# Block-diagonal keys moved from GpSimd to VectorE, and a wait for masks moved behind the norm, in three cross-attentions

## The chip, the cores and the metric

The kernel runs on one core of one Trainium2 chip. Its time is the device time of one execution in microseconds, the median over the runs. Beside the runs stands one execution taken by the hardware profiler. The engines are named as the profile has them: PE is TensorE (PEld its loads of the stationary operand), DVE is VectorE, ACT is ScalarE, POOL is GpSimd, SP is SyncE. PSUM is the accumulator memory (the tensor `banks`), SBUF the working memory.

## The reference

Four layers, each a cross-attention and then a feed-forward block, each of the eight steps as `x = x + step(layernorm(x))`. `x` is 4 x 512 x 128 and the context is 4 x 77 x 128, all in float32. L0, L2 and L3 are the three plain cross-attentions; they all have this form:

```
xn = layernorm(x)                       # L3: a second layernorm with gain and shift
q  = heads(xn @ Wq + bq) * scale        # L0, L2: 16 heads of 8; L3: 8 heads of 64, no biases
k, v = heads(ctx @ Wk + bk), heads(ctx @ Wv + bv)
s  = q @ k.T                            # L2: + mask * -1e9; L3: barred keys to -inf
x  = x + softmax(s) @ v @ Wo + bo
```

L1's attention (a latent one) and the four feed-forward blocks are other functions, which the change leaves alone.

## The kernel before

The residual `c.resid` stays in SBUF as 16 tiles of 128 tokens by 128 features (four tiles to a batch). The eight steps run one after another. Each is one block with an instruction stream for each engine, ordered by semaphores written out by hand, and ends with a barrier of all engines (`retire`). Nothing of a block is loaded before the barrier ahead of it.

`cross_attention` is called for L0, L2 and L3. FB is the number of 128-wide blocks of heads: 1 for L0 and L2, 4 for L3. The opening of the block goes like this.

- **SyncE** issues the loads of the four weights (L350) and, in L2 and L3, of the masks (L352).
- **TensorE** waits for all four weights, makes keys and values of all batches (L390, L396), and then runs `Norm.tensor` (L243): it transposes the normalised tiles, batch by batch, 0, 1, 2, 3, four tiles each. Behind that it waits for the block-diagonal keys (L476) and for the first normalised batch, and issues the query product (L403) and the scores of the first four tiles (L414 in L0 and L2, L417 in L3).
- **ScalarE** evicts the keys with their bias into `kT` (L495; in L3 in four pieces, L499, followed by the values, L502), and then runs `Norm.scalar`: the square root of the variance (L248), its own half of the staging (L260, batches 1 and 3), and the evictions of the transposed batches into `normT` (L265, with gain and shift L267).
- **VectorE** waits for the masks (L553), and in L3 makes `barred` from them (L555). Then comes `Norm.vector`: 16 statistics (L197), small operations of 16 elements (L201 to L208), the reciprocal, the bias (L219), and two rounds of staging (L225): batch 0, and once TensorE has transposed it, batch 2. The two rounds use the same buffer. Behind the norm it adds the bias to the values (L561, L0 and L2) and waits for the first scores, from which it takes the softmax (L574 or L577 for masks, L582, L583).
- **GpSimd** clears `v_all` (L357), and then makes the block-diagonal keys (L363): for each batch and each of the FB blocks one product of `kT`, repeated over the heads, with a matrix of zeros and ones that tells which feature belongs to which head. In L0 and L2 that is 4 products of 128 x 1232 elements, in L3 16 of 128 x 154. Then it waits for the last normalised batch and adds the output bias to the residual (L368), and later divides the softmax (L376).

The semaphore `kdiag_ready` counts the products, `kT_ready` the evictions of keys, `turned` the transposed batches, `ready` the evicted ones.

Of the kernel before, what the change touches and what calls it, by code (L numbers as in the profile page):

```python
# [19 lines left out]
ALU = mybir.AluOpType  # L20
# [3 lines left out]
P = 128  # L24
BATCH, SEQ, KEYS = 4, 512, 77
# [77 lines left out]
def bcast(ap, dims):  # L103

    for i, d in enumerate(dims):
        if d is not None:
            ap = ap.unsqueeze(i + 1)
    shape = [ap.shape[0]] + [s if d is None else d for d, s in zip(dims, ap.shape[1:])]
    return ap.broadcast_to(shape)
# [56 lines left out]
class Norm:  # L166
# [24 lines left out]
            self.high, self.low = (c.sb(ctx, f"{tag}_norm_{n}", [P, TILES * P], F32R) for n in ("high", "low"))  # L191
            self.parted = c.sem(f"{tag}_norm_parted")

    def vector(self, dve, parts=BATCH):
        c, step = self.c, InOrder(dve, self.order)
        for n in range(TILES):
            last = dve.bn_stats(self.stats[:, n, :], c.resid[:, n, :])  # L197
        step(last)
        me, mo = self.stats[:, :, 1], self.stats[:, :, 4]
        half, gap, spread = (self.work[:, i, :] for i in range(3))  # L200
        dve.tensor_tensor(half, me, mo, ALU.add)  # L201
        dve.tensor_tensor(spread, self.stats[:, :, 2], self.stats[:, :, 5], ALU.add)
        step(dve.tensor_tensor(gap, me, mo, ALU.subtract))
        dve.tensor_scalar(self.mean[:], half, 0.5, None, ALU.mult)
        step(dve.tensor_tensor(gap, gap, gap, ALU.mult))
        step(dve.tensor_scalar(spread, spread, 1.0 / P, None, ALU.mult))
        step(dve.scalar_tensor_tensor(out=self.var[:], in0=gap, scalar=0.25, in1=spread, op0=ALU.mult, op1=ALU.add))
        dve.tensor_scalar(gap, self.var[:], NORM_EPS, None, ALU.add).then_inc(self.var_ready, 1)  # L208
        dve.wait_ge(self.std_ready, 1)
        step(dve.reciprocal(self.rstd[:], self.std[:]))  # L210
        if self.inner_eps is not None:
            step(dve.tensor_tensor(half, self.var[:], self.rstd[:], ALU.mult))
            step(dve.tensor_tensor(half, half, self.rstd[:], ALU.mult))
            dve.tensor_scalar(spread, half, self.inner_eps, None, ALU.add).then_inc(self.var_ready, 1)
            dve.wait_ge(self.std_ready, 2)
            step(dve.reciprocal(half, self.std2[:]))
            step(dve.tensor_tensor(self.scale[:], half, self.rstd[:], ALU.mult))
        scale = self.rstd if self.inner_eps is None else self.scale
        dve.scalar_tensor_tensor(out=self.bias[:], in0=self.mean[:], scalar=-1.0, in1=scale[:], op0=ALU.mult, op1=ALU.mult).then_inc(self.scaled, 1)  # L219
        for b in range(0, BATCH, HALVES):  # L220
            if b >= HALVES:
                dve.wait_ge(self.turned, b - HALVES + 1)
            for t in range(TPB):
                n = b * TPB + t
                last = dve.tensor_scalar(self.stage[:, 0, t, :], c.resid[:, n, :], self.mean[:, n:n + 1], scale[:, n:n + 1], ALU.subtract, ALU.mult)  # L225
            last.then_inc(self.staged[0], 1)
        self.step = step
        for b in range(parts if self.split else 0):
            self.part(dve, b)
# [52 lines left out]
def cross_attention(c, tag, H, D, score_scale, mask, **norm_args):  # L282
# [14 lines left out]
    FB = H * D // P  # L297
    HB = H // FB
    GROUP = 4
# [4 lines left out]
    with ExitStack() as ctx:  # L304
# [3 lines left out]
        kT = c.sb(ctx, f"{tag}_kT", [P, FB, BATCH * KEYS])  # L308

        kdiag = c.sb(ctx, f"{tag}_kdiag", [P, BATCH, FB, HB, KEYS])  # L310
# [9 lines left out]
        norm = Norm(c, ctx, tag, banks=3 if FB == 1 else 2, **norm_args)  # L320
        w_in, mask_in, order, prepared, bias_added = (c.sem(f"{tag}_{n}") for n in ("w_in", "mask_in", "order", "prepared", "bias_added"))
        k_done, kT_ready, kdiag_ready, v_done, v_clear, v_ready, v_placed = (c.sem(f"{tag}_{n}") for n in (
            "k_done", "kT_ready", "kdiag_ready", "v_done", "v_clear", "v_ready", "v_placed"))
# [22 lines left out]
        with nc.Block() as block:  # L346
            @block.sync
            def _(sp):
                for sb, name in ((wk, "wk"), (wv, "wv"), (wq, "wq"), (wo, "wo")):
                    sp.dma_start(sb[:], c.dram[f"{tag}_{name}"]).then_inc(w_in, 16)  # L350
                if mask is not None:
                    sp.dma_start((masks if keep is None else keep)[:], c.dram[f"{tag}_mask"]).then_inc(mask_in, 16)  # L352

            @block.gpsimd
            def _(pool):
                if biased:
                    pool.memset(v_all[:], 0.0).then_inc(v_clear, 1)  # L357

                member = c.head16[:].rearrange("p (a g) -> p g a", g=GROUP) if FB == 1 else c.pairsum[:, 0:P:D].unsqueeze(1)
                for j in range(FB):  # L360
                    pool.wait_ge(kT_ready, j + 1)
                    for b in range(BATCH):
                        pool.tensor_tensor(kdiag[:, b, j].rearrange("p (g a) k -> p g a k", g=member.shape[1]),  # L363
                                           bcast(kT[:, j, b * KEYS:(b + 1) * KEYS], list(member.shape[1:]) + [None]),
                                           bcast(member, [None, None, KEYS]), ALU.mult).then_inc(kdiag_ready, 1)
                if biased:
                    norm.wait(pool)
                    pool.tensor_tensor(c.resid[:], c.resid[:], bcast(c.row(f"{tag}_bo"), [TILES, None]), ALU.add).then_inc(bias_added, 1)  # L368

                def divide(n, i):  # L370

                    for x in range(2):
                        pool.wait_ge(summed, n * 2 + x + 1)
                        half = slice(x * HALF, (x + 1) * HALF)
                        grid = prob[:, i % PROBS, :].rearrange("p (h k) -> p h k", h=H)[:, half]
                        pool.tensor_tensor(grid, grid, bcast(rsum[:, i % PROBS, half], [None, KEYS]), ALU.mult).then_inc(normed, 1)  # L376

                for n in range(2):
                    divide(n, n)
                with pool.Fori(0, BATCH - 1) as b:  # L380
                    for i in range(TPB):
                        divide(b * TPB + i + 2, i + 2)
                for n in range(TILES - TPB + 2, TILES):
                    divide(n, n)
# [164 lines left out]
            def _(dve):  # L549
                if biased:  # L550
                    dve.tensor_scalar(bq[:], c.vec(f"{tag}_bq"), score_scale, None, ALU.mult).then_inc(prepared, 1)
                if mask is not None:
                    dve.wait_ge(mask_in, 16)  # L553
                if mask == "barred":
                    dve.tensor_scalar(barred[:], keep[:], -1.0, 1e38, ALU.add, ALU.mult).then_inc(prepared, 1)  # L555
                norm.vector(dve)
                if biased:
                    dve.wait_ge(v_clear, 1)
                    dve.wait_ge(v_done, BATCH)
# [1566 lines left out]
```

## Time and profile before

| | |
|---|---|
| median of 3 runs | 2141.24 us (2137.2 to 2142.53) |
| profiled execution, its own time | 2141.22 us |
| its span, first to last instruction | 2138.4 us |
| mean granted clock of TensorE | 0.944 of full speed |
| busy: PE, DVE, ACT, POOL | 1886.9, 1249.9, 845.3, 708.8 us |

Busy times are sums over the whole span. A stretch is read from the timeline, where each row gives start, length, engine, line, operation, output and inputs, the number of instructions, and in brackets how long the engine stood idle ahead of them and what released it. The granted clock is given as a share of 2.4 GHz; it has two levels, 1.00 (2.4 GHz) and 0.50 (1.2 GHz).

### The profile page before, as it was taken

To read this page: it belongs to the slowest core of one execution; us is meant where nothing else is said; L and a number is where in the kernel's file an instruction comes from. 1 tells how busy PE (TensorE), PEld (TensorE's weight loads), DVE (VectorE), ACT (ScalarE), POOL (GpSimd) and SP (SyncE) were. 2 spreads that over 40 slices of the span, in tenths; PEclk is the share of its full clock that TensorE was granted. 3 is DMA by queue.
4 is the path that set the end of the run, shared out by engine and by line. 5 is a ranking of instruction groups with operands and counts; after the bars stand their busy time and mean duration, and the time that the engine had idled before them with its cause. 6 is when DMAs were issued, how large, how long until landed. Compare 5 with 4: busy or idle time off the path is not lost. (4 is left out here: it accounts for less than half of the span.)

```text
span 2138.4 us, 33394 instructions
## 1 busy us (share of the span) xinstructions
PE 1886.9 (88%) x12232; PEld 1327.0 (62%) x12232; DVE 1249.9 (58%) x2557; ACT 845.3 (40%) x1266; POOL 708.8 (33%) x587
## 2 busy tenths in 40 slices
PE   4886999779999999999978999779689999879798
PEld 2555999734444444444436888635357789847697
DVE  5766111376666666666645444479789965457433
ACT  2453444355555555555543222245400120055443
POOL 3331111057666666666650111133301302022000
PEclk7997999889999999999997999979889999979899
DMA  1000000100000000000000000000000100000000
GB/s 40 1 0 21 21 20 20 40 0 1 1 1 1 1 1 1 1 1 1 1 21 1 20 19 19 18 1 0 26 10 20 34 16 15 14 7 0 16 20 30
DMA packets 16595, 25.82 MB, mean 12 GB/s; under 512 B 2812, under 2 KB 10265, under 8 KB 16230
## 3 DMA queue, kind: packets, MB, share of 16 engines
q1 hardware_dynamic: 16022, 24.16, 3.7%
q8 instruction: 68, 1.11, 0.2%
q14 instruction: 41, 0.34, 0.1%
q10 hardware_dynamic: 464, 0.20, 0.0%
HBM read 23.31 MB, written 1.05 MB: 11 GB/s over the span
## 5 line engine op out<-in xcount | busy, mean ns | idle before, releaser
L1309 POOL TENSOR_TENSOR sb_L_total<-sb_L_total,sb_L_probT 128x512 f32<-128x512 f32 (+1 forms) x192 | 265.9, 1406 | 71.7 <-ACT sb_L_probT L1592 45.3
L1643 DVE TENSOR_REDUCE sb_L_top_tok<-banks 128x2 f32<-128x1024 f32 x128 | 156.0, 1221 | 39.6 <-PE banks L1401 39.6
L376 POOL TENSOR_TENSOR sb_L_prob<-sb_L_prob,sb_L_rsum 128x616 f32<-128x616 f32 (+1 forms) x96 | 98.1, 1043 | 229.6 <-DVE sb_L_rsum L592 229.6
L1592 ACT ACTIVATE sb_L_probT<-banks 128x1024 f32<-128x1024 f32 x128 | 130.5, 1019 | 103.3 <-PE banks L1434 103.3
L1952 DVE SCALAR_TENSOR_TENSOR sb_L2f_hid<-banks,sb_L2f_weight,sb_L2f_hid 128x512 f32<-128x512 f32 x192 | 134.5, 744 | 3.4 <-PE banks L88 1.9
L1444 PE MATMUL banks<-sb_L_probT,sb_L_v 128*64 128x512 f32 x512 | 136.1, 608 | 0.2 <-DVE sb_L_mixedT L1688 0.2
L1072 DVE SCALAR_TENSOR_TENSOR sb_resid<-banks,sb_L0f_weight,sb_resid 128x128 f32<-128x128 f32 x128 | 35.9, 344 | 164.2 <-PE banks L992 163.8
L1044 ACT ACTIVATE sb_L0f_hidden<-banks,sb_L0f_b 128x512 f32<-128x512 f32 x128 | 87.5, 688 | 112.1 <-PE banks L88 110.7
L1306 POOL TENSOR_TENSOR sb_L_total<-sb_L_probT 128x512 f32<-128x512 f32 x64 | 80.4, 1279 | 129.3 <-ACT sb_L_probT L1592 129.3
L518 ACT ACTIVATE sb_L_probT<-banks 77x512 f32<-77x512 f32 x160 | 89.7, 589 | 80.7 <-PE banks L428 80.7
L1041 ACT ACTIVATE sb_L1f_gate<-banks 112x512 f32<-112x512 f32 x96 | 57.3, 597 | 162.2 <-PE banks L88 162.2
L992 PEld LDWEIGHTS banks<-sb_L0f_w,sb_L0f_hidden 128*128 128x128 f32 x1024 | 119.2, 192 | 2.8
L992 PE MATMUL banks<-sb_L0f_w,sb_L0f_hidden 128*128 128x128 f32 x1024 | 119.4, 275 | 0.0
L2024 DVE SCALAR_TENSOR_TENSOR sb_resid<-banks,sb_L2f_weight,sb_resid 128x128 f32<-128x128 f32 x192 | 67.4, 351 | 69.2 <-PE banks L88 50.1
L414 PE MATMUL banks<-sb_L_kdiag,sb_L_qT 128*128 (+2 forms) x192 | 87.6, 599 | 17.5 <-DVE sb_L_prob L583 9.0
L992 PEld LDWEIGHTS banks<-sb_L1f_w,sb_L1f_hidden 112*128 112x128 f32 x768 | 92.0, 194 | 5.9 <-DVEq L1102 2.8
L992 PE MATMUL banks<-sb_L1f_w,sb_L1f_hidden 112*128 112x128 f32 x768 | 92.4, 278 | 2.4 <-DVEq L1102 2.4
L1086 DVE TENSOR_TENSOR sb_L1f_hidden<-sb_L1f_gate,banks 112x512 f32<-112x512 f32 x96 | 65.8, 687 | 49.0 <-PE banks L88 47.0
L428 PE MATMUL banks<-sb_ident,sb_L_prob 128*77 128x128 f32 x640 | 93.1, 280 | 0.0
L86 PE MATMUL banks<-sb_L2f_w_high,sb_L2f_norm_low 128*128 128x512 f32 x192 | 81.6, 425 | 9.8 <-DVE sb_L2f_hid L1952 9.7
L86 PE MATMUL banks<-sb_L2f_w_high,sb_L2f_hidT_low 128*128 128x384 f32 x256 | 86.2, 337 | 1.7 <-DVEq L2015 1.7
L87 PE MATMUL banks<-sb_L2f_w_low,sb_L2f_hidT_high 128*128 128x384 f32 x256 | 86.1, 336 | 0.0
(448 smaller groups left out, 4520.4 us busy)
## 6 DMA issues: line engine op xcount, KB each, us to landing
sb_L2f_w<-L2f_w SPq DMA_DIRECT2D x12, 256.0 KB, 2.7
sb_L2f_w<-L2f_w SPq DMA_DIRECT2D x4, 768.0 KB, 4.9
sb_L1f_w<-L1f_gu SPq DMA_DIRECT2D x8, 336.0 KB, 3.0
sb_L0f_w<-L0f_w SPq DMA_DIRECT2D x8, 259.0 KB, 2.8
sb_L0f_w<-L0f_w SPq DMA_DIRECT2D x8, 256.0 KB, 2.9
sb_L1f_w<-L1f_dn SPq DMA_DIRECT2D x8, 168.0 KB, 3.0
sb_L3f_w<-L3f_w SPq DMA_DIRECT2D x9, 129.0 KB, 2.1
sb_L3f_w<-L3f_w SPq DMA_DIRECT2D x9, 128.0 KB, 2.1
```

Source lines behind the costliest of these rows:

```text
L86: pe.matmul(out, sl, mh, start=start, stop=False)
L376: pool.tensor_tensor(grid, grid, bcast(rsum[:, i % PROBS, half], [None, KEYS]), ALU.mult).then_inc(normed, 1)
L414: last = pe.matmul(flat[:, a:e], qT[:, 0, t:t + P], keys.rearrange("p b j h k -> p (b j h k)")[:, a:e], start=True, stop=True)
L428: last = pe.transpose(ps[0:KEYS, TURN + g % 2, a * P:(a + 1) * P], prob[:, i, h * KEYS:(h + 1) * KEYS], c.ident[:])
L518: act.activation(probT[:, g * GROUP:(g + 1) * GROUP, :].rearrange("k h t -> k (h t)"), ps[0:KEYS, TURN + g % 2, :], ACT.Copy).then_inc(tur ...
L992: last = pe.matmul(ps[:, YBANK + b % 2, t * P:(t + 1) * P], hid[:, b % 2, f, t * P:(t + 1) * P], w2[:, u, f, :], start=(f == 0), stop=(f = ...
L1044: act.activation(hid[:, b % 2, f, :], ps[0:R, slot, :], func, bias=bias).then_inc(hid_ready, 1)
L1309: pool.tensor_tensor(sums[rows], sums[rows], probT[rows, k, h], ALU.add).then_inc(added[h], 1)
L1444: last = pe.matmul(O[HEAD[h]], v[:, turn % 2, k, HEAD[h]], probT[:, k, h, :], start=(k == 0), stop=False)
L1592: act.activation(probT[:, k], ps[:, slot:slot + 2, :], ACT.Exp).then_inc(exped, 1)
L1643: dve.tensor_reduce(top_tok[:, :, k:k + 1].rearrange("p h k -> p (h k)"), ps[:, banks:banks + 2, :], AX.X, ALU.max).then_inc(bound_read, 1)
L1952: dve.scalar_tensor_tensor(out=hid[:, n, :], in0=ps[:, n % BANKS, :], scalar=flat[:, bass.ds(n * L + e, 1)], in1=hid[:, n, :], op0=ALU.mul ...
```

## The change

`Norm.vector` takes a function `between` and calls it behind the first round of staging (batch 0), ahead of the wait for `turned` and the second round (batch 2). `cross_attention` hands it `spread_keys`, which makes the block-diagonal keys on VectorE with the same operands and the same semaphores as before on GpSimd, whose loop is removed. The wait for `mask_in` and the line that makes `barred` stand behind the norm instead of ahead of it.

```diff
-    def vector(self, dve, parts=BATCH):
+    def vector(self, dve, parts=BATCH, between=None):
...
             last.then_inc(self.staged[0], 1)
+            if b == 0 and between is not None:
+                between()
...
             def _(pool):
-                member = c.head16[:].rearrange("p (a g) -> p g a", g=GROUP) if FB == 1 else c.pairsum[:, 0:P:D].unsqueeze(1)
-                for j in range(FB):
-                    pool.wait_ge(kT_ready, j + 1)
-                    for b in range(BATCH):
-                        pool.tensor_tensor(kdiag[:, b, j].rearrange("p (g a) k -> p g a k", g=member.shape[1]),
-                                           bcast(kT[:, j, b * KEYS:(b + 1) * KEYS], list(member.shape[1:]) + [None]),
-                                           bcast(member, [None, None, KEYS]), ALU.mult).then_inc(kdiag_ready, 1)
...
             def _(dve):
+                def spread_keys():
+                    member = c.head16[:].rearrange("p (a g) -> p g a", g=GROUP) if FB == 1 else c.pairsum[:, 0:P:D].unsqueeze(1)
+                    for j in range(FB):
+                        dve.wait_ge(kT_ready, j + 1)
+                        for b in range(BATCH):
+                            dve.tensor_tensor(kdiag[:, b, j].rearrange("p (g a) k -> p g a k", g=member.shape[1]),
+                                               bcast(kT[:, j, b * KEYS:(b + 1) * KEYS], list(member.shape[1:]) + [None]),
+                                               bcast(member, [None, None, KEYS]), ALU.mult).then_inc(kdiag_ready, 1)
+
+                norm.vector(dve, between=spread_keys)
                 if mask is not None:
                     dve.wait_ge(mask_in, 16)
                 if mask == "barred":
                     dve.tensor_scalar(barred[:], keep[:], -1.0, 1e38, ALU.add, ALU.mult).then_inc(prepared, 1)
-                norm.vector(dve)
```

## Rows read from the trace of the kernel before

**Rows 1.** Timeline of the opening of L0, and of its loop.

```profile
12.53 3.18 DVE L197 BATCH_NORM_STATS2 sb_L_stats<-sb_resid 128x6 f32<-128x128 f32 x16
...
18.08 0.21 ACT L248 ACTIVATE sb_L_std<-sb_L_work 128x16 f32<-128x16 f32 x1
18.26 8.98 POOL L363 TENSOR_TENSOR sb_L_kdiag<-sb_L_kT,sb_head 128x1232 f32<-128x1232 f32 x4 [4.04 <-ACT sb_L_kT L495]
...
18.60 1.97 DVE L219 SCALAR_TENSOR_TENSOR sb_L_bias<-sb_L_mean,sb_L_rstd 128x16 f32<-128x16 f32 x1
20.49 7.09 DVE L225 TENSOR_SCALAR sb_L_stage<-sb_resid,sb_L_mean,sb_L_rstd 128x128 f32<-128x128 f32 x4
...
27.64 1.97 PE L243 MATMUL banks<-sb_ident,sb_L_stage 128*128 128x128 f32 x8 [8.31 <-DVE sb_L_stage L225]
...
31.82 1.11 PE L243 MATMUL banks<-sb_ident,sb_L_stage 128*128 128x128 f32 x4 [0.75 <-ACT sb_L_stage L260]
...
32.73 1.92 PE L403 MATMUL banks<-sb_normT,sb_L_wq 128*128 128x512 f32 x2
...
35.49 4.46 PE L414 MATMUL banks<-sb_L_kdiag,sb_L_qT 128*128 128x512 f32 x6 [0.84 <-ACT sb_L_qT L508]
...
66.09 2.33 PE L414 MATMUL banks<-sb_L_kdiag,sb_L_qT 128*128 x6
```

**Rows 2.** Groups by line and form: busy us, mean ns, idle before.

```profile
L583 DVE TENSOR_TENSOR sb_L_prob<-sb_L_prob,sb_L_top 128x1232 f32<-128x1232 f32 x16 | 23.1, 1442 | 0.6
...
L583 DVE TENSOR_TENSOR sb_L_prob<-sb_L_prob,sb_L_top 128x616 f32<-128x616 f32 x16 | 12.8, 800 | 0.5
```

**Rows 3.** Line L225 alone, L0 and L2: ns min/median/max, first and last start.

```profile
L225 DVE TENSOR_SCALAR sb_L_stage<-sb_resid,sb_L_mean,sb_L_rstd x16: 336/340/2362, 20.5 to 1397.0; 128x128 f32<-128x128 f32 x16
```

**Rows 4.** Timeline of the opening of L2.

```profile
1383.46 1.28 ACT L248 ACT_TABLE_LOAD   x1
...
1384.18 3.19 DVE L197 BATCH_NORM_STATS2 sb_L_stats<-sb_resid 128x6 f32<-128x128 f32 x16 [6.22 <-DMA sb_L_masks<-L_mask]
...
1388.10 2.27 DVE L203 TENSOR_TENSOR sb_L_work<-sb_L_stats 128x16 f32<-128x16 f32 x1
...
1393.32 0.21 ACT L248 ACTIVATE sb_L_std<-sb_L_work 128x16 f32<-128x16 f32 x1 [8.57 <-DVE sb_L_work L208]
...
1393.95 1.11 DVE L225 TENSOR_SCALAR sb_L_stage<-sb_resid,sb_L_mean,sb_L_rstd 128x128 f32<-128x128 f32 x4
...
1400.20 1.92 PE L403 MATMUL banks<-sb_normT,sb_L_wq 128*128 128x512 f32 x2
```

**Rows 5.** Timeline of the opening of L3.

```profile
1875.16 6.47 POOL L363 TENSOR_TENSOR sb_L_kdiag<-sb_L_kT,sb_pairsum 128x154 f32<-128x154 f32 x16 [70.69 <-ACT sb_L_kT L499]
...
1882.39 0.21 ACT L248 ACTIVATE sb_L_std<-sb_L_work 128x16 f32<-128x16 f32 x1
...
1886.69 1.11 DVE L225 TENSOR_SCALAR sb_L_stage<-sb_resid,sb_L_mean,sb_L_scale 128x128 f32<-128x128 f32 x4 [1.21 <-PE banks L243]
...
1888.22 1.64 ACT L260 ACTIVATE sb_L_stage<-sb_resid,sb_L_bias,sb_L_scale 128x128 f32<-128x128 f32 x4
...
1889.91 1.11 PE L243 MATMUL banks<-sb_ident,sb_L_stage 128*128 128x128 f32 x4 [0.93 <-ACT sb_L_stage L260]
...
1890.82 4.90 PE L403 MATMUL banks<-sb_normT,sb_L_wq 128*128 128x512 f32 x8
...
1896.41 1.32 PE L417 MATMUL banks<-sb_L_kdiag,sb_L_qT 128*128 128x154 f32 x8 [0.69 <-ACT sb_L_qT L510]
...
1904.59 2.42 PE L417 MATMUL banks<-sb_L_kdiag,sb_L_qT 128*128 128x154 f32 x8 [2.20 <-DVE sb_L_prob L577]
```

**Rows 6.** Stretches: length, busy PE, PEld, DVE, ACT, POOL, granted clock, DMA share, GB/s.

```profile
33.00:36.00 3.00, 2.16 (x3) 0.57 (x3) 0.00 (x0) 1.81 (x3) 2.35 (x1) 0.50 0.00 0
...
1894.00:1897.00 3.00, 2.31 (x8) 0.89 (x7) 0.00 (x0) 2.36 (x4) 0.00 (x0) 1.00 0.00 0
1904.00:1908.00 4.00, 3.41 (x10) 2.81 (x11) 3.73 (x8) 0.72 (x1) 1.84 (x4) 0.50 0.00 0
```

## The prediction

> **What bounds the kernel now.** I read the table by engine first (TensorE is busy for most of the span, so only a stretch in which it stands still can give much), and then the timeline of the opening of each of the three attentions, because the diff touches nothing else. In an opening TensorE goes through a fixed order: key and value products, transposes of the four normalised batches, then the query product, then scores. The query product stands behind all four transposes (the loop of Norm.tensor comes first in the program), and batch 2 is transposed only when VectorE has staged it. So I take the start of the first query product (L403) as the finish line of the opening: 32.73, 1400.20 and 1890.82 us [rows 1, 4, 5]. What comes behind it (query eviction, scores, softmax) has the same order before and after, and the next block begins behind a barrier of all engines, so a shift of that line should reach the end of the span.
>
> In L0 the reader is to see GpSimd's four key products, 8.98 us from 18.26, and VectorE's bias row and first staging round beside them: 1.97 us and 7.09 us, where the same four tiles take 1.11 us in L2 once GpSimd is done [rows 1, 4]. By line, a staged tile has a median of 340 ns and a longest of 2362 ns, which is the length of a GpSimd product (8.98 / 4 = 2.25) [rows 1, 3]. TensorE stands idle for 8.31 us in front of the transposes and names this staging. In L2 VectorE waits 6.22 us for the masks ahead of its first statistics, which pushes its small operations into GpSimd's products: one of 16 elements takes 2.27 us [rows 4]. In L3 VectorE waits for its masks in the same place, but there the square root of the norm, on ScalarE, begins only at 1882.39 behind ScalarE's evictions of keys and values, and GpSimd's sixteen short products (6.47 us from 1875.16) are over by then [rows 5].
>
> **The price of the products on VectorE.** No key product ran on VectorE. The nearest rows are the subtraction of the softmax, also a product-like operation of two SBUF tensors of which one is broadcast: 1442 ns for 1232 elements and 800 ns for 616 [rows 2]. That is 1.042 ns for each element and 158 ns fixed, so 319 ns for the 154 elements of L3. Independent instructions overlap a little: four staged tiles of 340 ns take 1.11 us, which is 83 ns less for each [rows 3, 4]. So I take 1.36 us for a long product, 5.44 us for four, and 0.236 us for a short one, 3.78 us for sixteen. Bounds: without the overlap 5.77 and 5.10 us; at the far end GpSimd's own times, 8.98 and 6.47 us; below, nothing in these rows lets the same elements go faster than 5.44, and I allow 5.1 and, for short ones, 2.6 (the elements alone at 1.042 ns, without anything fixed).
>
> **L0.** With GpSimd idle, the chain from the square root to the first staged tile is that of L2: 1393.32 to 1393.95, 0.63 us [rows 4]. L0's square root stands at 18.08 [rows 1], so staging runs from 18.71 to 19.82. The keys are there by then (GpSimd's products began on them at 18.26), so the new wait inside the products is free. Products from 19.74 (the overlap) to 25.18; second round to 26.29. TensorE followed staging by 0.06 us (20.49 + 7.09 = 27.58, then 27.64). ScalarE's half of batch 3, which before was late, is ready now, because ScalarE has nothing to do while VectorE multiplies; so batches 2 and 3 go through back to back. Eight transposes took 1.97 us; half of their pitch gives 0.88 us to the start of batch 3, and from there to the query product it was 31.82 to 32.73, 0.91 us. New query product: 26.35 + 0.88 + 0.91 = 28.14. Gain 4.59 us.
>
> **L2.** Statistics start at 1377.96 instead of 1384.18. From first statistic to square root L0 needs 5.55 us at most, which would be 1383.51, but ScalarE's table load runs from 1383.46 to 1384.74 [rows 1, 4], so the square root starts at 1384.75. Staging to 1386.49, products 1386.41 to 1391.85 (the eviction of the keys stands ahead of the table load in ScalarE's queue, so they are there), second round to 1392.96, query product at 1393.02 + 0.88 + 0.91 = 1394.81. Gain 5.39 us, of which the masks' wait and GpSimd's absence can't be told apart by adding: each alone leaves the other in the way. The wait for masks itself moves behind the norm, where they landed some 9 us earlier: nothing. Queued behind it are the placing of values and the first masked scores, which wait for TensorE until after the queries anyway. The DMA is issued as before, and nothing else stands in SyncE's queue.
>
> **L3.** The earlier statistics gain nothing: the square root stays at 1882.39, because ScalarE's own queue decides. The first round ended at 1886.69 - 1.21 = 1885.48 [rows 5]. VectorE then idled for those 1.21 us and staged batch 2 to 1887.80; now sixteen short products stand there, from 1885.40 to 1889.18, and batch 2 is staged at 1890.29. Before, batch 3 was late through ScalarE (staging 1888.22 to 1889.86) and its transposes started at 1889.91; now they start at 1890.35 + 0.88 = 1891.23. Query product at 1892.14: a loss of 1.32 us. The line that makes the barred mask (0.3 us) moves behind the norm, where VectorE waits for scores.
>
> **GpSimd** loses all 24 products. Its next work, adding the output bias to the residual, waits for the last normalised batch and starts when that is there, as before; VectorE's products are over by then, so the two don't meet.
>
> **The sum.** -4.59 - 5.39 + 1.32 = -8.66 us. The profiled execution took 2141.22 us (2.8 around its span of 2138.4), as good as the median of the runs, 2141.24. So 2141.22 - 8.66 = 2132.6 us, 0.40% less. With products at 5.77 and 5.10 the sum is -6.7; with 5.1 and 2.6 it is -10.5.
>
> **The rivals.**
> (a) TensorE's clock takes part back. Between batches 1 and 2 TensorE now idles through the products, and it pays for a lower clock afterwards. Against it: in L0 the granted clock was 0.50 (1.2 GHz) in the queries anyway, and a group of scores took 4.46 us where the steady loop has 2.33 [rows 1, 6]. For it: L3 reached 1.00 (2.4 GHz) in its queries, and its scores take 1.32 us a group then, 2.42 at the lower level [rows 5, 6]. If L3's climb is late by one group and half its queries, and one group of L2 falls low: 1.1 + 1 + 2.1, about 4 us; 2136.6. The Trainium skill (TensorE: Matmul & The Clock Gate, Why this matters for your kernels) advises against idle gaps between bursts of matmuls because the clock falls in them. By that rule this change, which makes such a gap in each opening, pays (a) in full: 2136.6. The trace agrees that the clock falls in idle stretches, but has it low already where the gap arises in L0.
> (b) The clock gives more. Transposes and queries now follow each other without the hole in front of batch 3, and a longer burst may have the clock up for the first scores: 2.1 us for each group of scores, up to three or four in the openings together; some 2126 to 2130 us, middle 2128.
> (c) The change doesn't do what it says: the long staging in L0 isn't GpSimd's doing. Then the first round still ends at 27.58, the products stand behind it, and the query product comes at 27.50 + 5.44 + 1.11 + 0.06 + 1.79 = 35.90; L0 loses 3.17, the sum is 3.17 - 5.39 + 1.32 = -0.9; 2140.3. Against it is the 2362 ns of a tile beside a product of 2.25 us.
> (d) Slower: the product has two broadcast inputs (keys over heads, membership over keys, with a stride), the rows have one. If that doubles it, L0 loses 0.85 instead of gaining 4.59, L2 loses 0.05 and L3 loses 5.10: 6.0 us slower, 2147.2. It decides from the factor at which 4.59 + 5.39 - 1.32 - (x - 1)(5.44 + 5.44 + 3.78) is nothing: x = 1.59, 2.2 us for a long product. Only the unlike access speaks for it; GpSimd, with the same access, gives no sign.
>
> **How the numbers follow.** Forecast 0.58, (a) 0.18, (b) 0.15, (c) 0.05, (d) 0.04. The forecast's own range, from its bounds and from runs that differ by 5 us among themselves, is 2129 to 2135. Extended to take in most of (a) and of (b): 2126.5 to 2137.5. A difference under 0.3% (6.4 us) can't be told from none here. The forecast clears it by 2 us, so nine tenths of it and all of (b) are faster, 0.67 in all, and a part of (a), say 0.05: 0.72. The rest of the forecast, of (a) and all of (c) are the same: 0.25. Slower: 0.03 of (d), whose middle lies close to the bound.
>
> **What would show it.** In the profile after: VectorE's first staging round in L0 in 1.1 us; four products of about 1.44 us behind it; the query products near 28.1, 1394.8 less the gain of L0 (about 1390.2), and later than before within L3's own opening by 1.3; GpSimd idle until the residual. Wrong would be products of 2 us or more, a staging round that stays long, a query product that waits for something other than batch 2, or scores at a clock unlike before.

## The result, and the profile after

The changed kernel took 2130.41 us, median of 8 runs (2128.86 to 2137.08), against 2141.79 for the kernel before beside it: ratio 0.9955, 95% interval 0.9942 to 0.9969. Its profiled execution took 2130.19 us, 11.0 less than that of before; the span fell from 2138.4 to 2128.2. The forecast was 2132.6, 0.40% less.

In the changed kernel the products are L553, staging still L225, transposes L245, the query product L398, scores L409 (L412 in L3), GpSimd's residual L363. The opening of L0, by its timeline (start us, length, engine, line, output and inputs, count, idle before):

```profile
18.42 0.17 DVE L219 SCALAR_TENSOR_TENSOR sb_L_bias<-sb_L_mean,sb_L_rstd 128x16 f32<-128x16 f32 x1
18.51 1.11 DVE L225 TENSOR_SCALAR sb_L_stage<-sb_resid,sb_L_mean,sb_L_rstd 128x128 f32<-128x128 f32 x4
19.54 5.49 DVE L553 TENSOR_TENSOR sb_L_kdiag<-sb_L_kT,sb_head 128x1232 f32<-128x1232 f32 x4
...
24.95 1.11 DVE L225 TENSOR_SCALAR sb_L_stage<-sb_resid,sb_L_mean,sb_L_rstd 128x128 f32<-128x128 f32 x4
...
26.11 1.97 PE L245 MATMUL banks<-sb_ident,sb_L_stage 128*128 128x128 f32 x8 [4.59 <-DVE sb_L_stage L225]
...
27.87 1.92 PE L398 MATMUL banks<-sb_normT,sb_L_wq 128*128 128x512 f32 x2
...
30.63 4.44 PE L409 MATMUL banks<-sb_L_kdiag,sb_L_qT 128*128 128x512 f32 x6 [0.84 <-ACT sb_L_qT L503]
```

Against [rows 1]: the bias takes 0.17 us instead of 1.97, the first round of staging 1.11 instead of 7.09, the products stand behind it, and the transposes of batches 2 and 3 run as eight without a hole. L2 and L3, against [rows 4, 5]:

```profile
1381.26 0.22 ACT L250 ACTIVATE sb_L_std<-sb_L_work 128x16 f32<-128x16 f32 x1
...
1382.92 5.49 DVE L553 TENSOR_TENSOR sb_L_kdiag<-sb_L_kT,sb_head 128x1232 f32<-128x1232 f32 x4
...
1391.26 1.91 PE L398 MATMUL banks<-sb_normT,sb_L_wq 128*128 128x512 f32 x2
...
1394.01 2.34 PE L409 MATMUL banks<-sb_L_kdiag,sb_L_qT 128*128 128x512 f32 x6 [0.84 <-ACT sb_L_qT L503]
...
1870.56 0.21 ACT L250 ACTIVATE sb_L_std<-sb_L_work 128x16 f32<-128x16 f32 x1
...
1873.59 3.75 DVE L553 TENSOR_TENSOR sb_L_kdiag<-sb_L_kT,sb_pairsum 128x154 f32<-128x154 f32 x16
1877.26 1.10 DVE L225 TENSOR_SCALAR sb_L_stage<-sb_resid,sb_L_mean,sb_L_scale 128x128 f32<-128x128 f32 x4
...
1880.18 4.36 PE L398 MATMUL banks<-sb_normT,sb_L_wq 128*128 128x512 f32 x8
...
1893.41 1.32 PE L412 MATMUL banks<-sb_L_kdiag,sb_L_qT 128*128 128x154 f32 x8 [2.20 <-DVE sb_L_prob L582]
```

In L2 the first three groups of scores take 2.34 us each (before: 4.47, 3.81 and 2.34), and in L3 the group that stood at 2.42 takes 1.32: the granted clock is another there. The two tables below carry the rest of the argument. The first counts each opening from the first load issued in the block to the first query product; the second has the length of each block, from its first load to the first load of the next (the last one to the end of the span).

| opening, us | L0 | L2 | L3 | sum |
|---|---|---|---|---|
| before | 20.32 | 22.45 | 23.12 | 65.89 |
| changed | 15.53 | 16.71 | 24.21 | 56.45 |
| difference | -4.79 | -5.74 | +1.09 | -9.44 |

| block, us | L0 | L0's experts and L1 | L1's experts | L2 | L2's mixture | L3 | L3's experts |
|---|---|---|---|---|---|---|---|
| before | 154.1 | 949.6 | 261.7 | 154.1 | 335.8 | 123.1 | 147.6 |
| changed | 148.8 | 949.9 | 263.6 | 145.4 | 336.0 | 120.9 | 151.4 |

The openings fell by 9.4 us. Behind them the three attentions became shorter by another 0.5, 2.9 and 3.3 us, and blocks that the change doesn't touch grew by 6.1 us (3.7 in L3's experts, 1.9 in L1's), so that the span fell by 10.2. In the scores of L2 and in L3's experts it is TensorE's granted clock that differs; for L1's experts the cause is not shown. Stretches of before and then of the changed kernel (from and to, length, busy time of PE, PEld, DVE, ACT, POOL, granted clock, DMA share, GB/s): the scores of L2, and the first 28 us of L3's experts.

```profile
1402.90:1417.90 15.00, 10.62 (x18) 4.60 (x18) 9.34 (x7) 3.19 (x4) 2.72 (x1) 0.70 0.00 0
1990.80:2018.80 28.00, 19.35 (x104) 16.78 (x104) 19.99 (x104) 15.45 (x25) 2.63 (x4) 0.70 0.08 20
```

```profile
1394.00:1409.00 15.00, 7.75 (x19) 3.67 (x20) 12.38 (x12) 3.71 (x3) 5.07 (x3) 0.94 0.00 0
1976.90:2004.90 28.00, 18.92 (x77) 16.96 (x78) 17.86 (x94) 13.66 (x22) 2.62 (x4) 0.51 0.07 20
```

The reader is to see that the same code runs at 0.70 in one and 0.94 in the other in L2, and the other way about, 0.70 and 0.51, in the experts.

### The profile page after: what moved, and what is told of

Read it like the earlier page. It is cut to its first block and busy times, and to the rows that moved or that the text cites. A ratio compares the mean times of both kernels' runs of the same rounds, so it can differ in the third digit from the quotient of the medians.

```text
span 2128.2 us, 33394 instructions
## 1 busy us (share of the span) xinstructions
PE 1882.4 (88%) x12232; PEld 1326.8 (62%) x12232; DVE 1251.0 (59%) x2581; ACT 845.9 (40%) x1266; POOL 684.7 (32%) x563
## 3 DMA queue, kind: packets, MB, share of 16 engines
q8 instruction: 68, 1.11, 0.2%
## 5 line engine op out<-in xcount | busy, mean ns | idle before, releaser
L409 PE MATMUL banks<-sb_L_kdiag,sb_L_qT 128*128 (+2 forms) x192 | 84.0, 578 | 18.0 <-DVE sb_L_prob L588 9.0
## 6 DMA issues: line engine op xcount, KB each, us to landing
sb_L1f_w<-L1f_gu SPq DMA_DIRECT2D x8, 336.0 KB, 3.0
```

## The experiments

Each run had the kernel before beside it on the same chip (2141.86, 2143.04 and 2141.43 us in the three groups: e1 to e4, e5 to e8, e9 and e10). The times are medians of 10 runs (e1 to e3) or 4 runs (the others); openings, blocks and rows are those of the one profiled execution of each. The diffs are shortened.

| | us | ratio, 95% | opening L0 | L2 | L3 |
|---|---|---|---|---|---|
| e1 masks only | 2141.21 | 0.9992, 0.9982 to 1.0003 | 20.43 | 19.98 | 24.92 |
| e2 products only | 2137.45 | 0.9975, 0.9965 to 0.9986 | 15.79 | 20.66 | 24.44 |
| e3 shadow | 2146.27 | 1.0021, 1.0011 to 1.0032 | 23.39 | 23.16 | 24.34 |
| e4 L3 on GpSimd | 2129.99 | 0.9948, 0.9931 to 0.9965 | 15.56 | 16.70 | 22.95 |
| e5 changed again | 2129.30 | 0.9944, 0.9923 to 0.9966 | 15.65 | 16.67 | 24.41 |
| e6 gap filled | 2124.02 | 0.9906, 0.9886 to 0.9926 | 14.75 | 15.83 | 23.53 |
| e7 rearranged | 2124.89 | 0.9911, 0.9892 to 0.9929 | 11.60 | 13.67 | 23.05 |
| e8 rearranged, warm | 2125.54 | 0.9924, 0.9903 to 0.9946 | 11.80 | 14.40 | 21.52 |
| e9 rearranged, held | 2125.79 | 0.9927, 0.9910 to 0.9943 | 12.63 | 13.74 | 23.10 |
| e10 held, warm | 2120.03 | 0.9909, 0.9892 to 0.9927 | 11.47 | 12.72 | 24.82 |

**e1, the wait for masks alone.**

```diff
-                if mask is not None: dve.wait_ge(mask_in, 16)   # and the barred line
                 norm.vector(dve)
+                if mask is not None: dve.wait_ge(mask_in, 16)   # and the barred line
```

> The kernel before with the wait for masks (and the line that makes barred) moved behind the norm; the products stay on GpSimd. The opening is counted from the first load issued in the block to the first query product. Theory (GpSimd's products hold up VectorE's staging, the wait for masks only decides which instructions meet them): L0 unchanged at 20.3 us; in L2 the small operations are done before the products begin, but the bias and the staging now meet all four of them, as in L0 before, so the opening falls only from 22.45 to about 20 us; L3 unchanged at 23.1. In all about 2.5 us less than before. Rival (the wait for masks is the cost in L2 by itself): L2 opens in 16.7 us, 5.7 us less.

L2 came as expected, 19.98 us: GpSimd's products now met the staging. VectorE in L2 of e1:

```profile
1381.94 0.17 DVE L208 TENSOR_SCALAR sb_L_work<-sb_L_var 128x16 f32<-128x16 f32 x1
...
1384.87 7.09 DVE L225 TENSOR_SCALAR sb_L_stage<-sb_resid,sb_L_mean,sb_L_rstd 128x128 f32<-128x128 f32 x4
```

It is the 7.09 of L0 before, in another block. L3 was 1.8 us longer than expected; its key and value products ran longer at the low clock (4.48 and 4.56 us instead of 3.78 and 3.60; values were first evicted 11.9 us into the block, before 10.2). The total can't be told from before.

**e2, the products alone.** The changed kernel with the wait for masks ahead of `norm.vector` again.

> The changed kernel with the wait for masks put back ahead of the norm. Theory: L0 opens in 15.5 us as in the changed kernel; in L2 the statistics start 6.4 us after the first load again, the products end 5.4 us after the first staging round, and the opening is about 21.1 us, only 1.3 less than before; L3 24.2, as changed. In all about 5 us less than before, so this and the run with the masks alone add up to less than the whole change (7.5 against 9.4 us in the openings). Rival (GpSimd is not the cause of the long staging): L0 stays at 20 us or more.

L0 kept its gain but for 0.3 us, L2 opened in 20.66 us. In L0 and L2 e1 gained 2.4 us and e2 6.3, together 8.7, and the whole change 10.5: the two edits help each other, by 1.8 us, as the expectations have it. The time fell by 4.4 us, for 5 expected.

**e3, the products a second time on GpSimd.**

```diff
+        shadow = c.sb(ctx, f"{tag}_shadow", [P, BATCH, FB, HB, KEYS])
...
+                    for b in range(BATCH):   # the removed loop, without its semaphore
+                        pool.tensor_tensor(shadow[:, b, j]...)
```

> The changed kernel, with GpSimd making the same products once more into a tile that nobody reads. Nothing waits for them. Theory (the products hold up VectorE by running on GpSimd at the same time): L0's first staging round takes 7 us again, VectorE's own products stand behind it, and the opening is about 23.4 us, worse than before; L2's about 23.2; L3 stays at 24.2, because GpSimd is done before the square root. In all 14 us more than the changed kernel, near 2145. Rival (only the wait for kdiag_ready or the place in the queue matters): nothing changes, 2130.

All three openings came within 0.2 us of the expectation. L0 of e3, rows of VectorE and then of GpSimd:

```profile
18.57 1.97 DVE L219 SCALAR_TENSOR_TENSOR sb_L_bias<-sb_L_mean,sb_L_rstd 128x16 f32<-128x16 f32 x1
20.46 7.09 DVE L225 TENSOR_SCALAR sb_L_stage<-sb_resid,sb_L_mean,sb_L_rstd 128x128 f32<-128x128 f32 x4
27.48 5.48 DVE L561 TENSOR_TENSOR sb_L_kdiag<-sb_L_kT,sb_head 128x1232 f32<-128x1232 f32 x4
...
18.23 8.98 POOL L366 TENSOR_TENSOR sb_L_shadow<-sb_L_kT,sb_head 128x1232 f32<-128x1232 f32 x4 [4.01 <-ACT sb_L_kT L498]
```

Nothing waits for the shadow, and the long staging is back with it. That is the hold itself.

**e4, L3's products on GpSimd.** The removed loop stands again under `if FB > 1`, and `between` is passed only for FB == 1.

> The changed kernel, with L3's sixteen products back on GpSimd; L0 and L2 as changed. Theory: L3 opens in 23.1 us instead of 24.2, so 1.1 us less than the changed kernel, near 2129.3, and 10.5 us less than before in the three openings. Rival (in L3 VectorE's products cost nothing, since the block of L3 became 2 us shorter in the profile): the same as the changed kernel or slower.

L3's opening fell by 1.26 us, but the block did not: 123.0 us against 120.9. In the profiles of before, e4, e7 and e9 it took 123.0 to 123.1 (in e1 124.4), and in those of the changed kernel, e2, e3 and e5, with the products between the rounds, 120.9 to 121.1. What the opening loses there comes back in the scores: their fourth group, 1.32 us in the changed kernel, takes 2.42 in e4, as before.

```profile
1890.89 2.42 PE L420 MATMUL banks<-sb_L_kdiag,sb_L_qT 128*128 128x154 f32 x8 [2.20 <-DVE sb_L_prob L590]
```

The block behind gives it away again. L3's experts took 147.3 us in e4, with a granted clock of 0.70 in their first 28 us, as before; in the changed kernel and e5 they took 151.4 and 151.3, at 0.51. L3 and its experts together took 270.7 us before, 270.3 in e4, and 272.1 to 272.6 in the four profiles with the products between the rounds. The place of the products doesn't set that clock alone: e1, which has them on GpSimd, also had 0.51 there, and 276.2 us. The medians of e4 and the changed kernel can't be told apart.

**e5, the changed kernel again.**

> The changed kernel once more, unaltered, beside the three that follow. Theory: openings 15.5, 16.7 and 24.2 us as in its first profile, and a median within 2 us of 2130.4. What differs between two profiles of it lies behind the openings, in TensorE's granted clock.

As expected. Its first group of scores in L0 took 2.34 us against 4.44 in the first profile, and the block of L0 146.6 against 148.8: the clock changes by itself between two executions.

**e6, the gap filled.** TensorE transposes the identity into a bank that nobody reads, behind batch 1.

```diff
             last.then_inc(self.turned, 1)
+            if b == 1 and fill is not None:
+                for _ in range(fill[1]):    # 20, in L3 12
+                    pe.transpose(self.c.ps[:, fill[0], 0:P], self.c.ident[:], self.c.ident[:])
```

> The changed kernel, with TensorE transposing the identity into an unused bank 20 times (12 in L3) between the first and the second pair of batches, where it stands idle for 4.6 us (2.7 in L3). Nobody reads the result. If the gap costs clock (the rival of the prediction that takes 4 us back): the queries and the first scores of L0 run at 2.4 GHz, a group of scores takes 2.3 us and not 4.4, and the time falls by 3 to 8 us. If the gap costs nothing, because the clock is low there in any case or comes back as soon: openings as in the changed kernel within 0.5 us, and the time within 2 us of it.

5.3 us less than e5 beside it (2120.25 to 2126.01 against 2128.43 to 2134.69). In L0:

```profile
21.08 2.35 PE L249 MATMUL banks<-sb_ident 128*128 128x128 f32 x20
...
27.04 1.02 PE L401 MATMUL banks<-sb_normT,sb_L_wq 128*128 128x512 f32 x2
28.91 2.33 PE L412 MATMUL banks<-sb_L_kdiag,sb_L_qT 128*128 128x512 f32 x6 [0.84 <-ACT sb_L_qT L506]
34.25 4.03 PE L412 MATMUL banks<-sb_L_kdiag,sb_L_qT 128*128 128x512 f32 x6 [3.01 <-DVE sb_L_prob L591]
```

Queries take 1.02 us instead of 1.92 (in e5 1.74), and each opening is 0.8 to 0.9 us shorter than in e5. The first group of scores takes 2.33, but e5 had 2.34 without the filling, so that part is no gain of it; the next one, behind 3.01 us of waiting for VectorE, takes 4.03 as before. In the two profiles the blocks of L0 and L2 are 1.6 and 2.7 us shorter than in e5, and L3's 0.2 longer.

**e7, the products spread further.**

```diff
+        if early is not None: early()       # ahead of the wait for the square root
...
+        if late is not None: late()         # behind both rounds of staging
...
+                if FB == 1:
+                    norm.vector(dve, between=lambda: spread_keys([0]), late=lambda: spread_keys(range(1, BATCH)))
+                else:
+                    norm.vector(dve, early=lambda: spread_keys(range(BATCH)))
...
-                pe.wait_ge(kdiag_ready, BATCH * FB)   # ahead of the queries
+                pe.wait_ge(kdiag_ready, 1 if FB == 1 else BATCH * FB)   # ahead of the first scores
```

> The changed kernel with the products spread further: in L0 and L2 the one of batch 0 between the two rounds of staging (where VectorE waits 1.2 us for the transposes) and the other three behind the second round, TensorE waiting for them only where it needs them; in L3 all sixteen ahead of the square root, where VectorE idles for 10 us. Theory: the openings lose what the products still cost, L0 12.3 us instead of 15.5, L2 13.5 instead of 16.7, L3 23.1 instead of 24.2; the scores wait 2.8 us behind the query as before, since the last product ends 1 us ahead of them. 7.5 us less than the changed kernel, near 2123. Rival (ScalarE's half of batch 3 is the next thing late): openings 1 us longer than that, 2125.

Against e5 the openings shrank by 8.4 us, the time by 4.4. Part of it went into a new meeting of the two engines. L0 of e7:

```profile
24.64 5.81 POOL L367 TENSOR_TENSOR sb_resid<-sb_resid,sb_rows 128x2048 f32<-128x2048 f32 x1 [10.68 <-ACT sb_normT L271]
25.71 2.31 PE L413 MATMUL banks<-sb_L_kdiag,sb_L_qT 128*128 128x512 f32 x6 [0.94 <-ACT sb_L_qT L508]
...
26.91 3.83 DVE L614 COPY sb_L_v_now<-sb_L_v_all 77x512 f32<-77x512 f32 x1
30.66 1.43 DVE L595 TENSOR_REDUCE sb_L_top<-banks 128x16 f32<-128x1232 f32 x1
```

GpSimd's residual begins with the last normalised batch, which is now early, and VectorE's copy of 0.42 us waits it out. The addition itself, 4.50 us elsewhere, takes 5.81: it began beside the last of VectorE's products, which ended at 26.08. The scores end at 28.02; the softmax begins at 30.66.

**e8, e7 with idle transposes** ahead of the weights (26 in each block) and behind the values of L3 (20).

> The kernel of the run before, with TensorE transposing the identity 26 times at the start of each of the three blocks, while it waits for the weights, and 20 times in L3 behind the values, while it waits for the norm. Nobody reads the result. If idle stretches of the opening cost clock: keys, values, transposes and queries run at 2.4 GHz, the openings are 1 to 2 us shorter, and the first groups of scores take 2.3 us; 4 to 8 us less than the run before. If not: no difference, or up to 1 us more in each opening where the transposes end behind the weights.

No difference to e7 in the time; L3's opening fell by 1.5 us, L2's rose by 0.7. In L0 the transposes ended at 16.91, later than the weights, and the granted clock still fell ahead of the queries, which took 1.85 us (in e7 1.02).

**e9, e7 with GpSimd's residual held** by `pool.wait_ge(v_placed, 1)`.

> The rearranged kernel, with GpSimd's addition of the output bias held until VectorE has placed the first values. Theory (in the run before, GpSimd's 4.5 us addition met VectorE's placing of values, 3.83 us instead of 0.42, and the softmax of the first tile in L0 began 2.6 us after its scores): the placing takes 0.4 us again, the softmax follows the scores, and 2.5 us are saved in L0, and in L2 as much as the clock leaves, none to 2.5. 2.5 to 5 us less than the rearranged kernel, 2120 to 2122.5. Rival (the placing is hidden behind the scores): no difference, 2125.

The copy took 0.42 us again, but the time didn't fall, and the expectation missed. In the profile the queries and the first scores of L0 ran at the low clock, 1.91 and 4.45 us (in e7 1.02 and 2.31), which took back more than the copy gave: the softmax began 20.0 us into the block, in e7 18.5. In L2 nothing was to be had, as the copy of e7 had ended at 1390.04 and its scores at 1391.40. Of the other three runs only the mean granted clock is on record, 0.946 over the span (in e7 0.948 to 0.951).

```profile
27.67 4.45 PE L414 MATMUL banks<-sb_L_kdiag,sb_L_qT 128*128 128x512 f32 x6 [0.93 <-ACT sb_L_qT L509]
```

**e10, e9 with idle transposes** in L2 (20 ahead of the weights, 8 behind the values) and L3 (20 and 20).

> The same, with idle transposes of the identity in L2 (20 at the start, 8 behind the values) and L3 (20 and 20), none in L0. If the low clock in the openings of L2 and L3 costs what the filled gap suggested: 3 to 5 us less than the run beside it. If the first scores fall low anyway in their own idle stretches: the same within 2 us.

The lowest median, 2120.03 us, and by the ratio 0.91% under before; the intervals of e6 to e10 overlap, so which of the five is best stays open. Its block of L0, where it is the same code as e9, took 140.2 us against 146.1. That is the size of the clock's share in one block, and most of the 8.6 us between the two profiles. L2 became 6.2 us shorter than in e9, L3 and its experts 4.3 us longer: what the idle transposes themselves gave is not shown.

## Why the prediction was right, point by point

**GpSimd's hold on VectorE** is shown from both sides: without the products beside it the staging takes 1.11 us (the changed kernel), and with the same products beside it, read by nobody, 7.09 us again (e3). The rival that the change doesn't do what it says fell with it. In L0 before, three of the four tiles lasted 2.31 to 2.36 us, about one product each (8.98 / 4 = 2.25), and the fourth, behind the last product, 0.34.

**The price of a product** was 1431 to 1436 ns and 309 to 314 ns, for 1442 and 319 taken; four took 5.49 us and sixteen 3.75, and from the first product to the next staging it was 5.41 and 3.67, for 5.44 and 3.78. Two broadcast inputs cost no more than one, so the rival that ended slower had no ground. By the line view of the changed kernel (ns min/median/max):

```profile
L553 DVE TENSOR_TENSOR sb_L_kdiag<-sb_L_kT,sb_pairsum x16: 309/310/314, 1873.6 to 1877.0; 128x154 f32<-128x154 f32 x16
L553 DVE TENSOR_TENSOR sb_L_kdiag<-sb_L_kT,sb_head x8: 1431/1433/1436, 19.5 to 1387.0; 128x1232 f32<-128x1232 f32 x8
```

**The openings:** L0 4.79 for 4.59, L2 5.74 for 5.39 (the square root came 6.71 us into the block, not 7.0), L3 a loss of 1.09 for 1.32. The sum was 9.44 for 8.66, so the forecast was low by 0.8.

**Behind the openings** lies the step that failed, the assumption that what comes behind the query product only shifts. L3 was right for its opening and wrong for its block, which became 2.2 us shorter; L2's block fell by 2.9 us more than its opening, and L3's experts grew by 3.7. Where the rows show it, the granted clock is what changed there: 0.94 for 0.70 in the scores of L2, 0.51 for 0.70 in the experts.

**The clock** was put into two rivals, one that takes back and one that gives more. The second was at work in the attentions, which became 6.8 us shorter behind their openings. The first was not, as it was put: L3's queries took 4.36 us instead of 4.90, and none of L2's first four groups of scores became slower. What took 6.1 us back lay in blocks that the change doesn't touch, which neither rival named, and the two nearly cancelled. So the total agrees with the sum of the openings partly by luck; it is e1 to e3, opening by opening, that bear the mechanism. Why the untouched blocks lost time is not settled. L3's experts had theirs back in e4, which differs from the changed kernel in L3's products alone; L1's experts took 262.1 us in e2, whose code up to there is that of the changed kernel, so their 1.9 us may be the difference of one execution from another. The rival of the gap was wrong as a loss against before, where TensorE stood idle for 8.31 us ahead of the transposes of L0 [rows 1], and right as a cost that was left: filled, it gave 5.3 us. The Trainium skill (TensorE: Matmul & The Clock Gate, Why this matters for your kernels) advises against idle gaps between bursts; e6 agrees, with 5.3 us, though the 2136.6 us that the prediction worked out by that rule did not come.

## What to carry to other kernels

Look at what a second engine runs beside a short run of VectorE instructions: if single instructions there last as long as one of the other engine's, moving that work onto VectorE itself, in series, can be quicker than leaving it beside. Price the move by the nearest instruction of the same size, and count each opening from its first load, since a total of two profiles hides several us of clock in either direction. When the path becomes shorter, look which other transfer or addition of the slow engine becomes early with it (e7).

## What was not expected of the hardware

VectorE's copy of 77 x 512 elements took 3.83 us beside GpSimd's addition and 0.42 without it. The Trainium skill (SBUF — State Buffer, Who interferes with whom) says that, where the two engines contend, the one that comes second waits for the whole instruction of the first; the copy's end at 30.74, with the addition's at 30.45, agrees.

In L0 the second to fourth groups of scores, behind idle stretches of 3.01 us and more, took 3.4 to 4.5 us in the twelve profiles and not 2.33; only e10 had a second group of 2.33. Fifty-two transposes whose result nobody reads, in three blocks, shortened the kernel by a quarter of a percent (e6 against e5).
